# Rank counts summed on VectorE and block sums in bf16 inside a token tower: one kernel, another order of work

## The chip, the cores and the metric

One core of a Trainium2 chip runs the whole program in one launch. The metric is device time in microseconds (us) from the launch to the end. The core's engines each run their own instruction queue in order: TensorE (PE, with its weight loads shown as PEld), VectorE (DVE), ScalarE (ACT), GpSimd (POOL), and SyncE (SP), which here only starts DMA transfers. They meet through semaphores.

## The reference, cut to what matters

```python
h = tok(x)                              # embedding, one-head attention, layer norm: 64 sequences x 256 tokens x 256
h = h + attn(layernorm(h))              # 16 heads of 16, ALiBi, causal
xf = layernorm(h)
routed = argmax(xf @ router_w.T + router_b, axis=-1)           # one of 32 experts for each token
h = h + relu(relu(xf @ w1[routed] + b1[routed]) @ w2[routed] + b2[routed])
```

The kernel computes the last line only for the chosen expert. For that it sorts the tokens by expert: each token gets a row in a table `rows`, cut into blocks of 128 rows that belong to one expert each. The change lies in the arithmetic that gives a token its row.

## The kernel before, in words

**Rounds.** The 64 sequences of 256 tokens (two tiles of 128 partitions) pass through some 50 named steps. Each engine runs a fixed list of steps per round. A round belongs to the 16 heads of one sequence (called sequence 0 below); the other steps in it work on neighbouring sequences, written +1, +2, +3 (later sequences, whose token stage comes first) or -1, -2, -3 (earlier ones, which are being routed). The table `PLACES` gives each step of each engine a number; `plan` (L147) sorts by it modulo 16 and so writes each engine's list, in which nothing is overtaken at run time.

**Routing.** For each token `choose` makes a one-hot row over the 32 experts. `rank` (L1258) counts on TensorE, into one PSUM tile of 3 x 32 columns, how many earlier tokens chose each expert (the strictly triangular `tri` and the all-ones `ones` as weights, bf16), after a first float32 product with a single contraction row that copies `row_at` (each expert's next free row) into all 96 columns. `take_rank` (L959) copies the 96 columns to SBUF as `ranks`. From there VectorE goes through `over`, `fresh`, `fresh_two`, `beyond`, `diagonal` and `spread`; `before` (L1271) sums `spread` over 32 contraction rows on TensorE, in float32, so that every partition knows the next free block of the table; then come `gap`, `jump`, `carry`, `position`, `pick_rank`, `sum_rank`, `place` and `next_row`, which writes `row_at` for the next sequence. GpSimd's `next_limit` moves the limits on and its `place` scatters the rows by indirect DMA.

**Attention.** Per head, `scores` (L1202, two bf16 products), `weights` on VectorE (L869) and on ScalarE (L678), `turn` (L1212, three float32 transposes), `evacuate` (even heads on VectorE, odd ones on ScalarE) and, every four heads, `mix` (L1220), whose 16 products have weights of 32 columns.

**Waits that matter below.** `turn` waits for ScalarE's exponentials of the head, `scores` for VectorE's `weights` two heads back, `norm_turn` for VectorE's `norm2` and `tok_mix`, `before` for `spread`. `stats2` on VectorE waits for GpSimd's `affine` of the same sequence, which waits for VectorE's `norm1`.

After the last sequence a second phase runs the experts over the table's 160 blocks (from about 1885 us). It is the same in both kernels.

Of the kernel before, what the change touches and what calls it, by code (L numbers as in the profile page):

```python
# [17 lines left out]
E, HID = 32, 64  # L18
EPS = 1e-5
TT = T // P  # L20
# [14 lines left out]


PLACES = {
    "ids": dict(SP=-63.88491),
    "gather": dict(Pool=-45.14966),
    "embed": dict(Pool=-36.35669),  # L40
    "embed_turn": dict(ACT=-37.54829, PE=-37.28802),
    "tok_qk": dict(ACT=-35.47195, PE=-36.25401, DVE=-33.97014),
    "tok_v": dict(PE=-34.60842, DVE=-33.62399),
    "tok_scores": dict(PE=-34.11351),
    "tok_softmax": dict(DVE=-32.70942, ACT=-32.263),
    "tok_turn": dict(ACT=-31.58658, PE=-32.2327, DVE=-28.87599),
    "tok_mix": dict(PE=-29.78052, DVE=-29.05498),
    "tok_out": dict(PE=-28.60041, DVE=-27.93234),
    "stats1": dict(DVE=-25.92234),
    "aggregate1": dict(DVE=-25.32701),  # L50
    "rstd1": dict(Pool=-20.07159),
    "norm1": dict(DVE=-21.62913),
    "affine": dict(Pool=-14.70669),
    "residual": dict(Pool=-10.39685),
    "stats2": dict(DVE=-16.06665),
    "aggregate2": dict(DVE=-15.616),
    "rstd2": dict(Pool=-12.45069),
    "norm2": dict(DVE=-12.73421),
    "norm_turn": dict(PE=-12.36074, ACT=-12.6121),
    "project_q": dict(ACT=-10.45917, PE=-11.35717, DVE=-8.39454),  # L60
    "project_k": dict(PE=-9.3103, ACT=-8.21932, DVE=-5.42853),
    "project_v": dict(ACT=-6.29698, PE=-6.72953),
    "split_q": dict(Pool=-3.382),
    "split_k": dict(Pool=0.37401),
    "stack": dict(SP=-4.46441),
    "scores": dict(PE=-0.29063),
    "weights": dict(ACT=1.2426, DVE=1.08212),
    "turn": dict(PE=2.50407),
    "evacuate": dict(ACT=3.2083, DVE=3.50905),
    "mix": dict(PE=7.03043),  # L70
    "recip": dict(DVE=17.88372, Pool=20.88652),
    "take_mix": dict(ACT=18.97314),
    "recip_turn": dict(PE=19.09323),
    "scale_mix": dict(DVE=19.44819),
    "out2": dict(PE=19.83054),
    "hidden_rows": dict(DVE=21.50278),
    "stats3": dict(DVE=21.77277),
    "aggregate3": dict(DVE=22.3535),
    "rstd3": dict(Pool=31.03283),
    "norm3": dict(DVE=27.85198),  # L80
    "router_turn": dict(ACT=29.49514, PE=29.20933),
    "logits": dict(PE=31.61636),
    "add_bias": dict(DVE=33.02168),
    "find_top": dict(DVE=34.06331),
    "match_top": dict(DVE=34.98636),
    "number_matches": dict(DVE=35.25276),
    "find_first": dict(DVE=35.73559),
    "choose": dict(DVE=35.97722),
    "name_expert": dict(Pool=37.40075),
    "rank": dict(PE=38.26159),  # L90
    "take_rank": dict(DVE=38.97432),
    "over": dict(DVE=39.43487),
    "fresh": dict(DVE=39.99116),
    "fresh_two": dict(DVE=40.85312),
    "beyond": dict(DVE=40.0373),
    "diagonal": dict(DVE=41.88893),
    "spread": dict(DVE=42.51757),
    "before": dict(PE=43.46918),
    "gap": dict(DVE=43.99205),
    "jump": dict(DVE=44.97315),  # L100
    "carry": dict(DVE=44.67135),
    "position": dict(DVE=46.88019),
    "next_row": dict(DVE=48.57522),
    "next_limit": dict(Pool=49.13877),
    "pick_rank": dict(DVE=48.40933),
    "sum_rank": dict(DVE=49.49528),
    "place": dict(DVE=50.15709, Pool=52.93385),
}
QUADS = 4
BY_HEAD = ("scores", "weights", "turn", "evacuate")  # L110
# [17 lines left out]
def later(s, k=1):  # L128

    return s.n >= k  # L130
# [39 lines left out]
def build(nc, a):  # L170
# [4 lines left out]
    with ExitStack() as ctx:  # L175
        def sb(name, shape, dt=F32):
            return ctx.enter_context(nc.sbuf_tensor(name, shape, dt))
# [26 lines left out]
        tri = sb("tri", [P, P], BF16)  # L204
        ones = sb("ones", [P, P], BF16)
        rev = sb("rev", [P, TT, E])
        ones_f = sb("ones_f", [E, P])
        blank = sb("blank", [P, ROW])
        two_sequences = sb("two_sequences", [P, TT], I32)

# [1 line left out]
        ids = [sb(f"ids{i}", [P, TT], I32) for i in range(2)]  # L212
# [40 lines left out]
        onehot = sb("onehot", [P, TT, E], BF16)  # L253
        row_at, limit = sb("row_at", [P, E]), sb("limit", [P, E])
        over, fresh, blocks_new = (sb(n, [P, E]) for n in ("over", "fresh", "blocks_new"))
        gap, carry, limit_half, limit_step = (sb(n, [P, E]) for n in ("gap", "carry", "limit_half", "limit_step"))
        ranks = sb("ranks", [P, 3, E])
        beyond, position = sb("beyond", [P, TT, E]), sb("position", [P, TT, E])
        new_col, blocks_col = sb("new_col", [E, 1]), sb("blocks_col", [E, 1])
        diag, spread = sb("diag", [E, E]), sb("spread", [E, E])  # L260
        place_m = sb("place_m", [P, TT, E])
        place_f = sb("place_f", [P, TT])
        place_i = [sb(f"place_i{i}", [P, TT], I32) for i in range(2)]
# [1 line left out]
        before = sb("before", [E, E])  # L265
# [34 lines left out]
        ps_c = bank("ps_c")  # L300
# [26 lines left out]
        carry_ready, position_ready, row_ready = (sem(n) for n in ("carry_ready", "position_ready", "row_ready"))  # L327
        before_done, ranks_ready = sem("before_done"), sem("ranks_ready")
# [417 lines left out]
        def _(dve):  # L746
            v = nc.vector
# [4 lines left out]
                last = v.tensor_copy(bv_rep[:, i, :], col.to_broadcast([P, P]))  # L752
            last.then_inc(dve_const, 1)
            v.memset(ones[:], 1.0)
            v.memset(ones_f[:], 1.0)
            v.memset(blocks_col[:], 1.0)
            for i in range(2):
                v.memset(vpad[i][:], 0.0)
# [200 lines left out]
            def take_rank(s):  # L959
                dve.wait_ge(rank_done, s.n + 1)  # L960
                if later(s):
                    dve.wait_ge(position_ready, s.n)
                    dve.wait_ge(row_ready, s.n)
                v.tensor_copy(ranks[:].rearrange("p t e -> p (t e)"), ps_c[:, 0:3 * E]).then_inc(ranks_ready, 1)

            def over_limit(s):
                dve.wait_ge(ranks_ready, s.n + 1)
# [81 lines left out]
            def place(s):  # L1049
                dve.wait_ge(place_step, 2 * s.n + 2)  # L1050
                if later(s, 2):
# [55 lines left out]
        def _(pe):  # L1107
            m = nc.tensor
# [149 lines left out]
            def rank(s):  # L1258
                pe.wait_ge(onehot_ready, s.n + 1)
                pe.wait_ge(h2_ready, next_or_last(s))  # L1260
                if later(s):
                    pe.wait_ge(row_ready, s.n)
                dst = ps_c[:, 0:3 * E]
                m.matmul(dst, ones_f[0:1, :], row_at[0:1, None, :].to_broadcast([1, 3, E]), start=True, stop=False, skip_group_check=True)
                m.matmul(dst[:, 0:E], tri[:], onehot[:, 0, :], start=False, stop=False, skip_group_check=True)
                m.matmul(dst[:, E:2 * E], ones[:], onehot[:, 0, :], start=False, stop=False, skip_group_check=True)
                m.matmul(dst[:, 2 * E:3 * E], ones[:], onehot[:, 0, :], start=False, stop=False, skip_group_check=True)
                m.matmul(dst[:, 2 * E:3 * E], ones[:], onehot[:, 1, :], start=False, stop=True, skip_group_check=True)
                m.matmul(dst[:, E:2 * E], tri[:], onehot[:, 1, :], start=False, stop=True, skip_group_check=True).then_inc(rank_done, 1)

            def blocks_before(s):  # L1271
                pe.wait_ge(spread_ready, s.n + 1)
                pe.wait_ge(ranks_ready, s.n + 1)
                m.matmul(ps_c[:, 0:E], ones_f[:], spread[:], start=True, stop=True).then_inc(before_done, 1)

            run_iterations(pe, "PE", dict(embed_turn=embed_turn, tok_qk=tok_qk, tok_v=tok_v, tok_scores=tok_scores, tok_turn=tok_turn,
                                    tok_mix=tok_mix, tok_out=tok_out, norm_turn=norm_turn, project_q=project_q, project_k=project_k, project_v=project_v,
# [85 lines left out]
```

## Time and profile before

| | |
|---|---|
| median of 3 runs | 2125.22 us (2123.38 to 2131.89) |
| the profiled execution: its own time, its span | 2128.76 us, 2127.0 us |
| mean granted TensorE clock | 0.978 |
| busy: PE, DVE, ACT, POOL | 2023.0, 1887.2, 1675.3, 1362.7 us |

The span runs from the first to the last instruction. Busy time is the union of an engine's instructions; a matmul's record reaches to its modelled end, so records of neighbouring matmuls overlap, and what one costs TensorE is read from start to start. The same holds for short VectorE instructions.

### The profile page before, as it was taken

The numbers are of one execution on the slowest core, as the hardware profiler recorded it, in microseconds if no ns is written. First come the engines' busy times: TensorE is split into PE (matmuls) and PEld (weight loads), VectorE is DVE, ScalarE is ACT, GpSimd is POOL, SyncE is SP. The second block draws the span as 40 slices with busy tenths as digits, with TensorE's granted clock in tenths as the row PEclk, the third lists the DMA queues.
The fourth block names the chain that finished last, engine by engine and source line by source line (L and its number), as shares of the span: only waits on it lengthen the run. The fifth ranks groups of instructions, "written<-read, shape, count | busy, mean of one in ns | idle before, by whom it ended". The sixth has DMA issues, their size and how long they took to land.

```text
span 2127.0 us, 62676 instructions
## 1 busy us (share of the span) xinstructions
PE 2023.0 (95%) x16710; PEld 1659.0 (78%) x16710; DVE 1887.2 (89%) x8424; ACT 1675.3 (79%) x6113; POOL 1362.7 (64%) x1849
## 2 busy tenths in 40 slices
PE   4899999999999999999999999999999999839997
PEld 3688888888888888888888888888888887627775
DVE  3599999999999999999999999999999999846654
ACT  1588888888888888888888888888888888817775
POOL 4456666666666666666666666666666665327776
PEclk7899999999999999999999999999999999969998
DMA  7644343445545444445554444444555443244764
GB/s 195 101 78 89 79 89 85 85 84 92 89 89 86 86 84 86 85 82 91 89 89 89 86 85 86 83 88 84 91 87 91 87 81 69 49 96 133 209 208 140
DMA packets 195740, 206.02 MB, mean 97 GB/s; under 512 B 36663, under 2 KB 183102, under 8 KB 195393
## 3 DMA queue, kind: packets, MB, share of 16 engines
q1 hardware_dynamic: 175426, 151.11, 40.9%
q0 software_dynamic: 19968, 50.90, 7.2%
q8 instruction: 143, 2.34, 0.5%
q14 instruction: 203, 1.66, 0.4%
HBM read 45.53 MB, written 59.90 MB: 50 GB/s over the span
## 4 chain that ended last, share of the span: by engine, by line
PE 83%; issue 6%; POOL 3%; ACT 2%; DVE 2%; DMA 2%; SPq 1%; POOLq 0%; DVEq 0%; ACTq 0%
PE ps_t L1217 17%; PE ps_b L1126 13%; PE ps_y L1233 9%; PE ps_a L1133 8%; PE ps_c L1133 7%; PE ps_a L1126 5%; PE ps_s L1210 5%; PE ps_c L1120 3%; POOL out_dram L606 3%; PE ps_a L1175 3%; PE ps_s L1209 3%; PE ps_a L1120 3%; PE ps_b L1160 2%; PE ps_b L1120 1%; ACT pr L684 1%
## 5 line engine op out<-in xcount | busy, mean ns | idle before, releaser
L684 ACT ACTIVATE pr<-sc,nmax 128x128 f32<-128x128 f32 (+1 forms) x2048 | 910.7, 450 | 100.4 <-DVE nmax L876 95.1
L876 DVE CUSTOM_DVE_ANT_0 sc<-ps_s,alibi 128x128 f32<-128x128 f32 (+1 forms) x2048 | 635.7, 349 | 32.2 <-issue 20.4
L1217 PE MATMUL ps_t<-ident,pr 128*128 128x128 f32 x3072 | 520.5, 278 | 4.9 <-ACT pr L684 4.4
L1217 PEld LDWEIGHTS ps_t<-ident,pr 128*128 128x128 f32 x3072 | 360.9, 141 | 88.5 <-issue 24.8
L684 ACT ACTIVATION_READ_ACCUMULATOR pr<-sc,nmax 128x1 f32 x2048 | 396.9, 194 | 0.0
L887 DVE COPY w_room<-ps_t 128x384 f32<-128x384 f32 x512 | 280.4, 548 | 1.3 <-PE ps_t L1217 1.1
L694 ACT ACTIVATE w_room<-ps_t 128x384 f32<-128x384 f32 x512 | 249.0, 486 | 37.6 <-PE ps_t L1217 37.4
L1210 PE MATMUL ps_s<-kst,qst 96*128 96x256 bf16 x1024 | 277.4, 271 | 0.0
L1209 PE MATMUL ps_s<-kst,qst 96*128 96x128 bf16 x1024 | 227.1, 222 | 9.2 <-DMA kst<-part 5.3
L1233 PE MATMUL ps_y<-w_room,vpad 128*32 128x256 f32 (+1 forms) x4096 | 219.5, 332 | 1.8 <-ACT w_room L694 1.8
L595 POOL DMA_INDIRECT rows_dram<-h,place_i x128 | 132.8, 1037 | 76.1 <-POOL h L590 53.6
L548 POOL TENSOR_TENSOR h1b<-h,attn_bias 128x512 f32<-128x512 f32 x64 | 81.1, 1268 | 151.9 <-DVE h L907 151.9
L1233 PEld LDWEIGHTS ps_y<-w_room,vpad 128*32 128x32 f32 x4096 | 107.5, 109 | 86.6 <-issue 42.4
L555 POOL CAST part<-rest 128x512 bf16<-128x512 f32 x128 | 78.0, 610 | 143.7 <-issue 138.8
L876 DVE DVE_READ_ACCUMULATOR2_ANT nmax<- 128x1 f32 x2048 | 164.6, 80 | 0.3
L510 POOL DMA_INDIRECT x<-in_tok_emb_dram,ids x128 | 133.1, 1039 | 39.4 <-issue 29.4
L557 POOL TENSOR_TENSOR part<-rest,part 128x512 bf16<-128x512 f32 x128 | 148.6, 1161 | 10.3
L810 DVE BATCH_NORM_STATS2 bn<-h 128x6 f32<-128x256 f32 x384 | 137.0, 412 | 0.4 <-POOL h L542 0.3
L1126 PE MATMUL ps_a<-xnT,wq 128*128 128x256 f32 x512 | 123.1, 384 | 0.9 <-ACT xnT L651 0.9
L1133 PE MATMUL ps_c<-wo,ynT 128*128 128x256 f32 x512 | 121.3, 380 | 1.3 <-DVE ynT L900 1.3
L1126 PE MATMUL ps_b<-xnT,wk 128*128 128x256 f32 x512 | 122.2, 382 | 0.0
L1133 PE MATMUL ps_a<-wv,xnT 128*128 128x256 f32 x512 | 121.1, 379 | 0.0
(186 smaller groups left out, 4895.0 us busy)
## 6 DMA issues: line engine op xcount, KB each, us to landing
qst<-part SPq DMA_DIRECT2D x384, 128.0 KB
kst<-part SPq DMA_DIRECT2D x384, 128.0 KB
alibi<-rows_dram SPq DMA_DIRECT2D x160, 132.0 KB, 2.6
rows_dram<-blank SPq DMA_DIRECT2D x60, 264.0 KB
rows_dram<-blank SPq DMA_DIRECT2D x1, 5280.0 KB
x<-in_tok_emb_dram,ids POOLq DMA_INDIRECT x128, 3.0
rows_dram<-h,place_i POOLq DMA_INDIRECT x128, 2.6
w_room<-in_w_dram SPq DMA_DIRECT2D x1, 2048.0 KB
```

Of the source, the lines that this page charges most:

```text
L557: g.tensor_tensor(part[i][:, 2, :, :], rest[i][:], part[i][:, 1, :, :], ALU.subtract).then_inc(part3_ready, 1)
L684: last = s_.activation(pr[h % 2][:, c0:c1], sc[h % 2][:, c0:c1], ACT.Exp, bias=nmax[:, h % 2, t:t + 1], scale=-1.0, accum_out=sums[s.par][ ...
L694: s_.activation(prT[h % (2 * QUADS)], ps_t[1][:, 0:3 * P], ACT.Copy).then_inc(prT_odd, 1)
L876: last = v.tensor_tensor_reduce(out=sc[h % 2][:, c0:c1], in0=ps_s[h % 2][:, c0:c1], in1=alibi[:, head_of(h), c0:c1], scale=-(DH ** -0.5), ...
L887: v.tensor_copy(prT[h % (2 * QUADS)], ps_t[0][:, 0:3 * P]).then_inc(prT_even, 1)
L1120: last = m.transpose(dst[:, c * T + t * P:c * T + (t + 1) * P], src[:, t, c * P:(c + 1) * P], ident[:])
L1126: last = m.matmul(dst, w[c], xt[:, c, :], start=(c == 0), stop=(c == CC - 1))
L1133: last = m.matmul(dst[:, t * n:(t + 1) * n], xt[:, c, t * P:(t + 1) * P], w[:, c, :], start=(c == 0), stop=(c == CC - 1))
L1209: m.matmul(dst[:, 0:P], q[:, hd, 0:P], k[:, hd, 0:P], start=True, stop=True)
L1210: m.matmul(dst[:, P:3 * P], q[:, hd, P:2 * P], k[:, hd, :], start=True, stop=True).then_inc(scores_done, 1)
L1217: last = m.transpose(ps_t[h % 2][:, i * P:(i + 1) * P], pr[h % 2][:, i * P:(i + 1) * P], ident[:])
L1233: last = m.matmul(ps_y[rows, gr * T + half * P:(gr + 1) * T], w, probs[:, T:3 * P] if half else probs[:, 0:T], start=(odd == 0 and half == ...
```

## The change

Three edits. (1) `rank` no longer adds `row_at`: the one-row float32 product goes, the two products of `ones` with the first tile's one-hot become one of 64 columns (the one-hot read twice), and the wait for `row_ready` goes. `take_rank` becomes an addition of `row_at`, broadcast over three groups, to the 96 PSUM columns. (2) `spread` is written in bf16, and `before` multiplies it in bf16 by the first 32 rows of `ones`; `ones_f` is gone. (3) All numbers in `PLACES` are new.

```diff
-    "affine": dict(Pool=-14.70669),
-    "residual": dict(Pool=-10.39685),
+    "affine": dict(Pool=-17.72739),
+    "residual": dict(Pool=-8.53654),
...
-                v.tensor_copy(ranks[:].rearrange("p t e -> p (t e)"), ps_c[:, 0:3 * E]).then_inc(ranks_ready, 1)
+                v.tensor_tensor(ranks[:], ps_c[:, 0:3 * E].rearrange("p (t e) -> p t e", e=E), row_at[:, None, :].to_broadcast([P, 3, E]),
+                                ALU.add).then_inc(ranks_ready, 1)
...
             def rank(s):
                 pe.wait_ge(onehot_ready, s.n + 1)
                 pe.wait_ge(h2_ready, next_or_last(s))
-                if later(s):
-                    pe.wait_ge(row_ready, s.n)
                 dst = ps_c[:, 0:3 * E]
-                m.matmul(dst, ones_f[0:1, :], row_at[0:1, None, :].to_broadcast([1, 3, E]), start=True, stop=False, ...)
-                m.matmul(dst[:, 0:E], tri[:], onehot[:, 0, :], start=False, stop=False, ...)
-                m.matmul(dst[:, E:2 * E], ones[:], onehot[:, 0, :], start=False, stop=False, ...)
-                m.matmul(dst[:, 2 * E:3 * E], ones[:], onehot[:, 0, :], start=False, stop=False, ...)
+                m.matmul(dst[:, 0:E], tri[:], onehot[:, 0, :], start=True, stop=True, ...)
+                m.matmul(dst[:, E:3 * E], ones[:], onehot[:, 0, None, :].to_broadcast([P, TT, E]), start=True, stop=False, ...)
                 m.matmul(dst[:, 2 * E:3 * E], ones[:], onehot[:, 1, :], start=False, stop=True, ...)
                 m.matmul(dst[:, E:2 * E], tri[:], onehot[:, 1, :], start=False, stop=True, ...).then_inc(rank_done, 1)
...
-                m.matmul(ps_c[:, 0:E], ones_f[:], spread[:], start=True, stop=True).then_inc(before_done, 1)
+                m.matmul(ps_c[:, 0:E], ones[0:E, :], spread[:], start=True, stop=True).then_inc(before_done, 1)
```

What the new numbers do to each engine's list of one round (only stretches that differ; `w3` is `weights` of turn 3, `e4` `evacuate` of turn 4; other sequences in brackets):

```
PE     before  recip_turn(-1) tok_out(+2) turn1 norm_turn(+1) scores4 out2(-1)     after  recip_turn norm_turn turn1 scores4 tok_out out2
       before  project_q(+1) scores5 ... project_k(+1) scores7                      after  scores5 project_q ... scores7 project_k
       before  embed_turn(+3) mix1 before(-2) turn9 ... tok_scores(+3) turn12       after  embed_turn before mix1 turn9 ... turn12 tok_scores
ACT    before  w2 norm_turn(+1) e1                                                  after  norm_turn w2 e1
POOL   before  residual(+1) embed(+3) ... next_limit(-2) affine(+2)                 after  embed residual ... affine next_limit
SP     the same list
DVE before  w0 sum_rank(-3) e14(-1) recip(-1) find_top(-2) w1 place(-3) tok_mix(+2) match_top w2 tok_turn(+2) number_matches norm2(+1)
            scale_mix(-1) e0 find_first choose tok_out(+2) w3 w4 hidden_rows(-1) e2 stats3(-1) stats1(+2) w5 aggregate3 aggregate1
            take_rank(-2) w6 over e4 project_q(+1) fresh beyond w7 fresh_two w8 e6 diagonal w9 norm1(+2) spread project_k(+1) w10 e8
            norm3(-1) gap w11 carry jump w12 e10 tok_qk(+3) w13 tok_v(+3) position w14 tok_softmax(+3) e12 stats2(+2) w15
            aggregate2 pick_rank next_row(-2) add_bias(-1)
DVE after   w0 tok_turn(+2) recip(-1) place(-3) e14(-1) w1 next_row(-3) find_top norm2(+1) match_top tok_mix(+2) number_matches w2
            scale_mix(-1) find_first e0 w3 tok_out(+2) choose w4 stats1(+2) hidden_rows(-1) e2 aggregate1 w5 stats3(-1) w6
            take_rank(-2) e4 project_q(+1) over w7 aggregate3 fresh w8 fresh_two e6 w9 beyond diagonal norm3(-1) spread project_k(+1)
            w10 gap e8 w11 jump norm1(+2) carry position w12 e10 tok_qk(+3) w13 tok_v(+3) w14 stats2(+2) tok_softmax(+3) pick_rank
            e12 w15 aggregate2 sum_rank(-2) add_bias(-1)
```

## Rows read from the trace of the kernel before

**Rows 1.** The chain that ended last, shares of the span by engine.
```profile
PE 83%; issue 6%; POOL 3%; ACT 2%; DVE 2%; DMA 2%; SPq 1%; POOLq 0%; DVEq 0%; ACTq 0%
```

**Rows 2.** Stretches: start:end, us, then each engine's busy us (instructions), clock, DMA.
```profile
145.00:300.00 155.00, 155.00 (x1347) 129.73 (x1340) 150.45 (x701) 132.12 (x492) 104.00 (x144) 1.00 0.44 89
300.00:860.00 560.00, 559.38 (x4814) 466.79 (x4813) 543.09 (x2515) 474.91 (x1758) 374.08 (x518) 1.00 0.48 87
...
1420.00:1770.00 350.00, 348.93 (x2994) 290.91 (x2993) 339.52 (x1574) 296.03 (x1094) 233.04 (x323) 1.00 0.46 84
```

**Rows 3.** Who waited for whom, 300 to 1700 us: us in total, times, longest.
```profile
PEld ps_t L1217 <- ACT pr L684: 9.3, 50, 0.4
DVE sc L876 <- issue: 13.7, 45, 0.7
```

**Rows 4.** Timeline of TensorE around `rank`: start us, length us, what.
```profile
999.92 0.98 PE L1133 MATMUL ps_c<-router,xfT 128*128 128x32 f32 x8
...
1010.90 0.27 PE L1210 MATMUL ps_s<-kst,qst 96*128 96x256 bf16 x1
1011.01 0.49 PE L1217 MATMUL ps_t<-ident,pr 128*128 128x128 f32 x3
...
1011.40 0.27 PE L1210 MATMUL ps_s<-kst,qst 96*128 96x256 bf16 x1
1011.60 0.46 PE L1264 MATMUL ps_c<-row_at,ones_f 1*128 1x96 f32 x2
1011.99 0.19 PE L1265 MATMUL ps_c<-onehot,tri 128*128 128x32 bf16 x1
1012.03 0.18 PE L1266 MATMUL ps_c<-onehot,ones 128*128 128x32 bf16 x1
...
1012.13 0.53 PE L1217 MATMUL ps_t<-ident,pr 128*128 128x128 f32 x3
1012.49 1.89 PE L1126 MATMUL ps_b<-xnT,wk 128*128 128x256 f32 x8
...
1027.91 0.98 PE L1133 MATMUL ps_c<-router,xfT 128*128 128x32 f32 x8
```

**Rows 5.** Timeline of the weight loads at `rank` and `before`, columns as in rows 4.
```profile
1011.60 0.29 PEld L1264 LDWEIGHTS ps_c<-row_at,ones_f 1*128 1x128 f32 x2 [0.16 <-issue]
1020.35 0.29 PEld L1274 LDWEIGHTS ps_c<-spread,ones_f 32*128 32x128 f32 x2 [0.20 <-issue]
```

**Rows 6.** Timeline of TensorE around `before`, columns as in rows 4.
```profile
1020.36 0.40 PE L1274 MATMUL ps_c<-spread,ones_f 32*128 32x32 f32 x2
1020.69 0.55 PE L1217 MATMUL ps_t<-ident,pr 128*128 128x128 f32 x3
```

**Rows 7.** VectorE's forms, 300 to 1700 us: busy us, mean ns, idle before.
```profile
L822 DVE TENSOR_SCALAR xf<-h 128x256 f32<-128x256 f32 x100 | 76.8, 806 | 0.0
L822 DVE TENSOR_SCALAR xhat<-h,mv,rstd 128x256 f32<-128x256 f32 x100 | 36.6, 408 | 0.0
L971 DVE TENSOR_TENSOR over<-ranks,limit 128x32 f32<-128x32 f32 x50 | 33.8, 676 | 0.0
L964 DVE COPY ranks<-ps_c 128x96 f32<-128x96 f32 x50 | 12.5, 250 | 1.0
L927 DVE TENSOR_TENSOR lg<-ps_c,router_b 128x64 f32<-128x64 f32 x49 | 10.6, 216 | 0.0
L1029 DVE TENSOR_TENSOR carry<-fresh,gap 128x32 f32<-128x32 f32 x50 | 9.0, 180 | 0.0
```

**Rows 8.** Timeline of VectorE and GpSimd in the same round, columns as in rows 4.
```profile
1013.07 0.66 DVE L971 TENSOR_TENSOR over<-ranks,limit 128x32 f32<-128x32 f32 x1
1020.61 1.53 DVE L822 TENSOR_SCALAR xf<-h 128x256 f32<-128x256 f32 x2
...
1012.41 1.27 POOL L523 TENSOR_TENSOR xb<-x,tok_bias 128x512 f32<-128x512 f32 x1
1020.51 1.16 POOL L557 TENSOR_TENSOR part<-rest,part 128x512 bf16<-128x512 f32 x1
```

More of the change, by code:

```diff
@@ L37 @@
 PLACES = {
[L38 to L52, printed above, removed]
-    "affine": dict(Pool=-14.70669),
-    "residual": dict(Pool=-10.39685),
[L55 to L107, printed above, removed]
+    "ids": dict(SP=-77.71708),
+    "gather": dict(Pool=-49.02537),
+    "embed": dict(Pool=-41.0733),
+    "embed_turn": dict(ACT=-37.27982, PE=-37.36514),
+    "tok_qk": dict(ACT=-35.64399, PE=-35.90882, DVE=-34.33444),
+    "tok_v": dict(PE=-34.72327, DVE=-33.72897),
+    "tok_scores": dict(PE=-33.50359),
+    "tok_softmax": dict(DVE=-32.58368, ACT=-32.49613),
@@ new lines @@
+    "tok_turn": dict(ACT=-31.07899, PE=-31.76835, DVE=-30.95476),
+    "tok_mix": dict(PE=-30.35784, DVE=-29.4287),
+    "tok_out": dict(PE=-28.3105, DVE=-28.12302),
+    "stats1": dict(DVE=-26.80233),
+    "aggregate1": dict(DVE=-26.3206),
+    "rstd1": dict(Pool=-19.57325),
+    "norm1": dict(DVE=-19.7181),
+    "affine": dict(Pool=-17.72739),
+    "residual": dict(Pool=-8.53654),
+    "stats2": dict(DVE=-16.79338),
+    "aggregate2": dict(DVE=-16.10576),
+    "rstd2": dict(Pool=-15.3386),
+    "norm2": dict(DVE=-13.73039),
@@ new lines @@
+    "norm_turn": dict(PE=-13.05252, ACT=-13.07818),
+    "project_q": dict(ACT=-10.71177, PE=-10.88596, DVE=-8.31846),
+    "project_k": dict(PE=-9.41512, ACT=-8.88702, DVE=-5.1842),
+    "project_v": dict(ACT=-6.21704, PE=-6.71459),
+    "split_q": dict(Pool=-2.94955),
+    "split_k": dict(Pool=-2.18977),
+    "stack": dict(SP=-14.54919),
+    "scores": dict(PE=-0.44616),
+    "weights": dict(ACT=0.96135, DVE=0.82126),
+    "turn": dict(PE=2.4299),
+    "evacuate": dict(ACT=2.79216, DVE=3.52604),
@@ new lines @@
+    "mix": dict(PE=6.86754),
+    "recip": dict(DVE=17.09714, Pool=17.31051),
+    "take_mix": dict(ACT=18.65816),
+    "recip_turn": dict(PE=18.89102),
+    "scale_mix": dict(DVE=19.12905),
+    "out2": dict(PE=20.39822),
+    "hidden_rows": dict(DVE=21.38011),
+    "stats3": dict(DVE=22.7546),
+    "aggregate3": dict(DVE=23.82739),
+    "rstd3": dict(Pool=29.80434),
+    "norm3": dict(DVE=26.69377),
+    "router_turn": dict(ACT=29.58588, PE=28.60032),
+    "logits": dict(PE=31.49027),
+    "add_bias": dict(DVE=32.22099),
@@ new lines @@
+    "find_top": dict(DVE=34.07247),
+    "match_top": dict(DVE=34.26978),
+    "number_matches": dict(DVE=34.66365),
+    "find_first": dict(DVE=35.35112),
+    "choose": dict(DVE=36.72946),
+    "name_expert": dict(Pool=37.05845),
+    "rank": dict(PE=38.19023),
+    "take_rank": dict(DVE=39.08131),
+    "over": dict(DVE=39.74843),
+    "fresh": dict(DVE=40.24133),
+    "fresh_two": dict(DVE=41.22007),
+    "beyond": dict(DVE=41.84382),
+    "diagonal": dict(DVE=42.61704),
+    "spread": dict(DVE=42.72178),
@@ L108 @@
+    "before": dict(PE=42.72998),
+    "gap": dict(DVE=43.36454),
+    "jump": dict(DVE=44.24152),
+    "carry": dict(DVE=44.29342),
+    "position": dict(DVE=44.38501),
+    "next_row": dict(DVE=49.92952),
+    "next_limit": dict(Pool=46.94924),
+    "pick_rank": dict(DVE=47.50664),
+    "sum_rank": dict(DVE=48.12781),
+    "place": dict(DVE=49.26456, Pool=51.30035),
 }
@@ L206, in build @@
         rev = sb("rev", [P, TT, E])
-        ones_f = sb("ones_f", [E, P])
         blank = sb("blank", [P, ROW])
@@ L259, in build @@
         new_col, blocks_col = sb("new_col", [E, 1]), sb("blocks_col", [E, 1])
-        diag, spread = sb("diag", [E, E]), sb("spread", [E, E])
+        diag, spread = sb("diag", [E, E]), sb("spread", [E, E], BF16)
         place_m = sb("place_m", [P, TT, E])
@@ L754, in _ @@
             v.memset(ones[:], 1.0)
-            v.memset(ones_f[:], 1.0)
             v.memset(blocks_col[:], 1.0)
@@ L1260, in rank @@
                 pe.wait_ge(h2_ready, next_or_last(s))
-                if later(s):
-                    pe.wait_ge(row_ready, s.n)
                 dst = ps_c[:, 0:3 * E]
[L1264 to L1267, printed above, removed]
+                m.matmul(dst[:, 0:E], tri[:], onehot[:, 0, :], start=True, stop=True, skip_group_check=True)
+                m.matmul(dst[:, E:3 * E], ones[:], onehot[:, 0, None, :].to_broadcast([P, TT, E]), start=True, stop=False, skip_group_check=True)
                 m.matmul(dst[:, 2 * E:3 * E], ones[:], onehot[:, 1, :], start=False, stop=True, skip_group_check=True)
```

## The prediction

> **What bounds the kernel now.** I read the chain of waits first: TensorE holds 83% of the path, so only what TensorE stops doing, or has to wait for, can move the end [rows 1]. Then the table by stretches: from 145 to 1770 us TensorE is busy practically without a gap (155.00 of 155, 559.38 of 560) at granted clock 1.00, its upper level, and VectorE is busy 543.09 of 560, that is 97% [rows 2]. So there are two full engines, and the reader is to keep both in mind. The same router products of two neighbouring sequences start at 999.92 and 1027.91 us, so a round takes 28.0 us [rows 4]; 1625 us of saturated stretch are 58 rounds. The waits in 300 to 1700 us come third: in 50 rounds TensorE's weight loads wait 9.3 us for ScalarE's exponentials, 0.19 us a round, always the same one [rows 3]. Nothing else in a round holds it up.
>
> **What the change takes from TensorE.** A score product of 256 columns is followed by the next group 0.11 us later (1010.90 to 1011.01). The one before `rank` starts at 1011.40, so the next group could start at 1011.51; `rank` starts at 1011.60 and `turn` behind it at 1012.13, so `rank` costs 0.62 us a round [rows 4]. The five bf16 products take little of it (1011.99 to 1012.13, 0.04 then about 0.025 us each); the one-row product with its two float32 passes takes 0.39 us, and 0.09 us go in front of it. There the weight load starts only together with its product, after 0.16 us of idle time, and both passes' loads are 0.29 us long [rows 5]. `before`, with 32 rows, shows the same pattern (0.20 us idle, 0.29 us of loads). After the change four products of 128 rows are left. Lower bound 0.10 us (four at 0.025); upper bound 0.29 us, if the 0.16 us of idle time belongs to the waits and stays. I take 0.13 us, since the four remaining products look like the four bf16 ones that the row shows. Saved: 0.49 us a round, at least 0.33 and at most 0.52.
>
> The Trainium skill (TensorEngine Tiling (Array Packing), Key Properties) says that changing the tiling mode drains TensorE. The idle load of rows 5 agrees, 0.16 us; by that rule the gap goes with the one-row product, which is the value I take.
>
> `before` starts at 1020.36 and `turn` follows at 1020.69: 0.33 us, of which 0.29 us are the loads of the two float32 passes [rows 5, 6]. In bf16 there is one pass. Lower bound 0.03 us, as a full-height bf16 product; upper bound 0.33 us, since it still has 32 rows. I take half, 0.17 us, one pass of two; saved 0.16 us (0 to 0.30). It moves ahead of `mix` 1, so the changes of shape are the same three as before in another order: I cost that at nothing. Other swaps on TensorE (`norm_turn` and `turn` 1 ahead of `tok_out`; `scores` 5 and 7 ahead of the projections; `turn` 12 ahead of `tok_scores`) issue the same products; they cost only what they may come to wait for.
>
> Sum on TensorE: 0.49 + 0.16 = 0.65 us a round, a floor of 27.35 us (bounds 27.2 to 27.7). Over 58 rounds that is 38 us.
>
> **What VectorE must do in 27.35 us.** Busy time is 543.09/20 = 27.15 us a round [rows 2]. Part of this is being blocked: `over` takes 676 ns where `carry`, of the same shape, takes 180; the two normalizations `xf` average 806 ns where `xhat` takes 408 [rows 7]. In the timeline `over` (1013.07, 0.66 us) lasts as long as GpSimd's addition `xb` (1012.41 to 1013.68), and `xf` starts just behind the start of GpSimd's subtraction (1020.51 to 1021.67), whose end its first half has to await [rows 8]. Blocked time is 0.50 + 0.80 = 1.3 us, so the work itself is 25.85 us. The other 0.85 us of a round is waiting, 0.27 us of it at `weights` [rows 3], which can start no earlier than TensorE's scores; I take most of it to shrink with TensorE. So 25.85 + 1.3 leaves 0.2 us in the new floor: VectorE just keeps up if it is blocked no more than now.
>
> The Trainium skill (SBUF — State Buffer, SBUF: two separate sides) gives the rule: VectorE and GpSimd share a port pair as an exclusive lock, and a VectorE instruction with two SBUF inputs, or in a two-port mode, is fully blocked by a GpSimd instruction. The trace agrees, with 0.50 us on `over`. It is the rule that speaks against the new order: third rival.
>
> I laid out the new lists against each other, with spacings as the timelines show them. GpSimd's `embed` moves ahead of `residual`, into time in which GpSimd waited, so `xb` is over before `over` starts; `over` moves behind `project_q`, when GpSimd still waits for that result; `norm3` starts ahead of the second subtraction. Both blocks of today go. New ones: `choose` meets `embed`'s first addition (about 0.3 us), `fresh_two` the first subtraction (0.25 us), `jump` and `norm1` the second one (0.5 us). Together about 1.05 us, against 1.3. An addition in `take_rank` instead of the copy (250 ns for 96 columns) lies between the addition of 64 columns, 216 ns, and one and a half times that, 324 ns [rows 7]: -0.03 to +0.07 us, I take 0. `ones_f`'s one fill at the start: nothing.
>
> Four places have little room in this layout, each about 0.2 to 0.4 us: `tok_mix` in front of the earlier `norm_turn`; `weights` 5, now behind `stats1` and `hidden_rows`, in front of `scores` 7; `spread`, now behind `norm3`, in front of an earlier `before`; `stats2`, now ahead of `tok_softmax`, behind GpSimd's `affine` of a later `norm1`. What TensorE waits there stops all its queue. I allow 0.1 us a round for them together. Moves with room to spare: `next_limit` behind `affine` (its limits are read half a round later), `next_row` (read half a round later), `place` (its two scatters start earlier), `gather` (two transfers, needed a third of a round later). SP's list is the same, so no transfer of ids or stacked operands passes another. The waits for `row_ready` that go were long fulfilled.
>
> **Sum.** 28.0 - 0.65 + 0.1 = 27.45 us a round; 58 x 0.55 = 32 us. Fill, the drain from 1770 us on, and the expert phase stay as they are. The profiled execution took 2128.76 us and would take 2097; the median of the runs shown is 3.5 us lower, so 2093 us.
>
> **Rivals.** A change within 0.5% (10.6 us) could not be told from none with this kernel.
> *The products shrink less.* The 0.16 us in front of `rank` stays as a wait and `before` keeps its 0.33 us: 0.33 - 0.1 = 0.23 us a round, 13 us, 2112. For it: `rank` still has two waits, `before` still 32 rows. Against it: `turn` has two waits too and starts 0.11 us behind its neighbour [rows 4].
> *VectorE takes over.* TensorE's work shrinks, but VectorE, at 97%, does not finish earlier, because its waits stay 0.85 us and its blocks 1.3: a round of 28.0, 2125 us. For it: 0.2 us of room. Against it: `weights`, where the largest wait lies, reads TensorE's scores, which come earlier.
> *Blocked ports, slower.* The new order puts VectorE's two-input steps beside GpSimd's long instructions: `choose`, `fresh_two`, `jump` and `norm1` each blocked for 0.8 us, as much as `xf` now, would be 2.4 to 3.2 us instead of 1.3. With 25.85 us of work and 0.3 us of waits the round is then 28.55 at the lower figure: +0.55 us, 32 us, 2157. It decides above 1.2 us of blocks, cancels the gain at 1.85 and makes the kernel slower by more than 0.5% from 2.05. For it: the full lists meet differently than a layout by hand says. Against it: GpSimd is idle for 33% of the time (374.08 of 560 us busy), so most steps can miss it [rows 2].
> *The change does not do what it says* is not likely on TensorE: the float32 passes are removed in the code itself.
>
> **How the numbers follow.** Forecast (27.2 to 27.65 us a round, 2079 to 2106): 0.60. Products shrink less: 0.12. VectorE takes over: 0.15. Blocked ports: 0.13. Faster 0.72 (the first two), same 0.15, slower 0.13. The likeliest case alone reaches from 2079 to 2106; the range for 8 in 10 goes up through the second and third rival's own spread, to 2130, and leaves out the slower case and some 5% below 2078, where the `turn` wait would vanish too (0.19 x 58 = 11 us more).
>
> **What would show it.** `rank` from 0.62 to about 0.13 us between its neighbours, without idle time before its first load; `before` near 0.17 us; rounds of 27.45 us between router products; `over` near 180 ns and `xf` near 408. If TensorE shows gaps before `scores` 7, `norm_turn`, `before` or `tok_turn` of over 0.5 us in sum, or VectorE's `choose`, `jump` or `norm1` stand at 0.8 us and more, I am wrong, and the third or second rival holds. If `rank` still takes 0.3 us, the first does.

## The result, and the profile after

The changed kernel takes 2074.64 us (2074.34 to 2075.71, 4 runs); the kernel before, on the same chip, 2127.36 (2123.38 to 2131.89, 4 runs). The ratio is 0.9752, 95% interval 0.973 to 0.9775. The forecast of 2093 us had the direction and the mechanism right; the saving is 52.7 us where the sum had 32, and the time lies below the range.

The profiled execution took 2075.71 us with a span of 2074.0 (before 2128.76 and 2127.0). Steady rounds first. Timelines of TensorE: the router products of two sequences 35 rounds apart before, then 36 rounds apart after.

```profile
409.75 0.98 PE L1133 MATMUL ps_c<-router,xfT 128*128 128x32 f32 x8
...
1391.91 0.98 PE L1133 MATMUL ps_c<-router,xfT 128*128 128x32 f32 x8
```

```profile
424.18 0.98 PE L1132 MATMUL ps_c<-router,xfT 128*128 128x32 f32 x8
...
1405.57 0.98 PE L1132 MATMUL ps_c<-router,xfT 128*128 128x32 f32 x8
```

982.16 / 35 = 28.06 us a round before, 981.39 / 36 = 27.26 after: 0.80 us less, where 0.55 was forecast. TensorE around `rank` and `before` in the kernel after (answers to [rows 4, 6]):

```profile
1008.61 0.27 PE L1209 MATMUL ps_s<-kst,qst 96*128 96x256 bf16 x1
1008.72 0.18 PE L1261 MATMUL ps_c<-onehot,tri 128*128 128x32 bf16 x1
...
1008.83 0.53 PE L1216 MATMUL ps_t<-ident,pr 128*128 128x128 f32 x3
...
1015.73 0.60 PE L1119 MATMUL ps_a<-ident,x 128*128 128x128 f32 x4
1016.26 0.18 PE L1269 MATMUL ps_c<-spread,ones 32*128 32x32 bf16 x1
1016.38 0.86 PE L1232 MATMUL ps_y<-w_room,vpad 128*32 128x256 f32 x16
```

`rank` now starts 0.11 us behind the score product, as any neighbour does, and its four products are over 0.11 us later: 0.51 us saved of 0.62. `before` lasts 0.12 us instead of 0.33. Its weight load (answers to [rows 5]) still starts only together with its product, after 0.17 us of idle time:

```profile
1016.26 0.09 PEld L1269 LDWEIGHTS ps_c<-spread,ones 32*128 32x128 bf16 x1 [0.17 <-issue]
```

Who waited, 300 to 1700 us (answers to [rows 3]; us in total, times, longest), and a stretch (answer to [rows 2]):

```profile
DVE sc L874 <- issue: 37.7, 55, 1.1
DVE sc L874 <- PE ps_s L1209: 9.1, 42, 0.6
PEld ps_t L1216 <- issue: 30.7, 155, 0.2
PEld ps_t L1216 <- ACT pr L683: 1.1, 4, 0.3
```

```profile
300.00:860.00 560.00, 559.13 (x4866) 470.00 (x4868) 534.36 (x2587) 490.24 (x1810) 382.88 (x534) 1.00 0.53 90
```

VectorE, with a shorter round, is busy 95.4% and waits 37.7 us ahead of the scores line, before 13.7, without a releaser that the profile shows, and 9.1 us more for TensorE's scores: it now follows TensorE.

The turn's wait of 9.3 us in 50 rounds is listed with 1.1. The list leaves out idle times of 0.15 us and less, so the timeline has to be read at that turn, before (TensorE, then its load) and after:

```profile
1001.73 0.27 PE L1210 MATMUL ps_s<-kst,qst 96*128 96x256 bf16 x1
1001.95 0.55 PE L1217 MATMUL ps_t<-ident,pr 128*128 128x128 f32 x3
1001.94 0.31 PEld L1217 LDWEIGHTS ps_t<-ident,pr 128*128 128x128 f32 x3 [0.17 <-ACT pr L684]
```

```profile
998.99 0.27 PE L1209 MATMUL ps_s<-kst,qst 96*128 96x256 bf16 x1
999.15 0.55 PE L1216 MATMUL ps_t<-ident,pr 128*128 128x128 f32 x3
```

The turn's first product starts 0.22 us behind the score product before and 0.16 after, where a neighbour starts 0.11 behind. The means from 300 to 1700 us are 0.23 and 0.17; the load is idle 0.19 and 0.13. So the wait became shorter and did not vanish. The listed 0.19 us had cost TensorE 0.12 a round, and 0.06 of that came back.

VectorE's forms, 300 to 1700 us (answers to [rows 7]):

```profile
L820 DVE TENSOR_SCALAR xf<-h 128x256 f32<-128x256 f32 x104 | 37.5, 398 | 0.2
L1021 DVE TENSOR_TENSOR position<-beyond,gap 128x64 f32<-128x64 f32 x52 | 26.0, 500 | 0.0
L952 DVE TENSOR_TENSOR onehot<-rev,best 128x64 bf16<-128x64 f32 x51 | 17.9, 351 | 0.0
L1038 DVE TENSOR_TENSOR row_at<-ranks,carry 128x32 f32<-128x32 f32 x51 | 14.7, 289 | 0.0
L962 DVE TENSOR_TENSOR ranks<-ps_c,row_at 128x96 f32<-128x96 f32 x52 | 12.8, 247 | 0.0
L970 DVE TENSOR_TENSOR over<-ranks,limit 128x32 f32<-128x32 f32 x52 | 9.2, 176 | 0.0
```

Three of these had no block before, and are new ones now (the kernel before, same stretch):

```profile
L954 DVE TENSOR_TENSOR onehot<-rev,best 128x64 bf16<-128x64 f32 x50 | 11.2, 224 | 1.7
L1022 DVE TENSOR_TENSOR position<-beyond,gap 128x64 f32<-128x64 f32 x50 | 10.5, 211 | 0.0
...
L1039 DVE TENSOR_TENSOR row_at<-ranks,carry 128x32 f32<-128x32 f32 x49 | 9.0, 183 | 0.0
```

Both old blocks (1.3 us) are gone; the new ones are 0.29 at `jump`, 0.13 at `choose` and 0.11 at `next_row`, 0.53 us together. Each of the three runs beside a GpSimd instruction in nearly every round and ends 0.05 to 0.08 us behind that one's end (medians).

### The profile page after: what moved, and what is told of

It reads as the page before. It is cut to its first block, busy times and chain, and to the rows that moved or that the text cites. A ratio compares the mean times of both kernels' runs of the same rounds, so it can differ in the third digit from the quotient of the medians.

```text
span 2074.0 us, 62163 instructions
## 1 busy us (share of the span) xinstructions
PE 1968.5 (95%) x16454; PEld 1625.6 (78%) x16454; DVE 1815.6 (88%) x8423; ACT 1677.0 (81%) x6113; POOL 1359.2 (66%) x1849
## 4 chain that ended last, share of the span: by engine, by line
PE 83%; issue 7%; POOL 4%; DMA 2%; DVE 2%; ACT 1%; SPq 1%; POOLq 0%; DVEq 0%; ACTq 0%
PE ps_t L1216 17%; PE ps_b L1125 13%; PE ps_y L1232 9%; PE ps_a L1132 8%; PE ps_c L1132 8%; PE ps_a L1125 5%; PE ps_s L1209 5%; PE ps_c L1119 3%; POOL out_dram L605 3%; PE ps_s L1208 3%; PE ps_a L1174 3%; PE ps_a L1119 3%; PE ps_b L1159 3%; PE ps_b L1119 1%; PE ps_t L1295 1%
## 5 line engine op out<-in xcount | busy, mean ns | idle before, releaser
L683 ACT ACTIVATION_READ_ACCUMULATOR pr<-sc,nmax 128x1 f32 x2048 | 401.7, 196 | 0.0
L808 DVE BATCH_NORM_STATS2 bn<-h 128x6 f32<-128x256 f32 x384 | 142.9, 412 | 0.2
L536 POOL TENSOR_TENSOR xg<-xhat,gamma 128x512 f32<-128x512 f32 x64 | 82.5, 1289 | 50.8 <-DVE xhat L820 50.8
```

Source lines behind the costliest of these rows:

```text
L683: last = s_.activation(pr[h % 2][:, c0:c1], sc[h % 2][:, c0:c1], ACT.Exp, bias=nmax[:, h % 2, t:t + 1], scale=-1.0, accum_out=sums[s.par][ ...
```

## The experiments

All ratios are to runs of the kernel before on the same chip in the same batch (its median was 2125 to 2129 us). The round is the mean between router products from about 400 to 1400 us; "old order" is the table `PLACES` of before.

| run | us | ratio (95%) | round, us |
|---|---|---|---|
| e1 both products, old order | 2096.72 | 0.9868 (0.9851 to 0.9884) | 27.57 |
| e2 old products, new order | 2119.36 | 0.9974 (0.9964 to 0.9984) | 27.97 |
| e3 `rank` alone, old order | 2107.47 | 0.9909 (0.9892 to 0.9926) | 27.86 |
| e4, e12 `before` over 128 rows | 2073.33, 2068.04 | 0.9755 (0.9734 to 0.9776), 0.9723 (0.9709 to 0.9737) | 27.17, 27.20 |
| e5 one-row product added | 2086.32 | 0.98 (0.9784 to 0.9816) | 27.48 |
| e6 full-height product added | 2076.24 | 0.9754 (0.9737 to 0.977) | 27.28 |
| e7 VectorE load, changed kernel | 2094.29 | 0.9844 (0.9827 to 0.986) | 27.56 |
| e8 VectorE load, kernel before | 2130.63 | 1.0016 (0.9998 to 1.0034) | 28.11 |
| e9 e1 and `over` moved | 2092.82 | 0.9831 (0.9815 to 0.9848) | 27.49 |
| e10 e1 and `embed` moved | 2090.73 | 0.9824 (0.9808 to 0.984) | 27.46 |
| e11 e9 and `norm3` moved | 2117.5 | 0.9951 (0.9936 to 0.9967) | 27.94 |
| e13 VectorE's, GpSimd's lists new | 2080.38 | 0.9785 (0.9765 to 0.9806) | 27.30 |
| e14 TensorE's, ScalarE's lists new | 2145.61 | 1.0087 (1.0061 to 1.0112) | 28.32 |
| e15 the changed kernel again | 2075.61 | 0.9754 (0.9732 to 0.9777) | 27.26 |

**e1 to e3: products and order apart.** e1 is the changed kernel with the old table, e2 the kernel before with the new one, e3 is e1 with `before` in float32 again.

```diff
 # e1 (against the changed kernel)
-    "over": dict(DVE=39.74843),
+    "over": dict(DVE=39.43487),
...
 # e3 (against e1)
-                m.matmul(ps_c[:, 0:E], ones[0:E, :], spread[:], start=True, stop=True).then_inc(before_done, 1)
+                m.matmul(ps_c[:, 0:E], ones_f[:], spread[:], start=True, stop=True).then_inc(before_done, 1)
```

> Both product edits in the old order of work. Theory A (TensorE's work sets the round, the order adds the rest): rank 0.62 to 0.11 us and before 0.33 to about 0.12 us, so 0.72 us a round if VectorE, blocked as before (over, xf), keeps up: a round of 27.3 us, 58 rounds, 42 us off, about 2084 us; fill unchanged (first rank product near 141 us). Theory B (the order is what lets VectorE keep up; in the old order it is blocked 1.3 us and becomes the bound): the round stays above 27.7 us, at most 17 us off, 2108 us or more.

> The new order of work with the old products. Theory A: TensorE keeps its 28.0 us of work a round and loses only the wait at turn (0.1 to 0.19 us) and the slow fill (5.5 us): 6 to 11 us plus 5.5 us off, 2110 to 2116 us. Theory B (the order carries most of the gain): 25 us or more off, 2100 us or less.

> The edit of rank and take_rank alone, old order, before still in float32. Theory A: 0.51 us a round, 30 us off, about 2097 us, 12 us above the kernel with both products edited. Theory B (VectorE takes over in the old order): not over 17 us off, 2108 us or more.

The order alone saves 0.09 us a round, the products in the old order 0.49, both 0.80. So the products' 0.72 us (0.51 + 0.21) come through whole only in the new order: 27.97 - 27.26 = 0.71. In the old order new waits take the rest. e1 lies between its two theories, and e2 saved less than either of its two had. e3 nearly meets its second one: `rank` alone brings only 0.20 of its 0.51 us in the old order, and `before` then adds 0.29, more than its own 0.21. Waits in e1, 300 to 1700 us, and its stretch:

```profile
PEld ps_s L1208 <- DVE nmax L874: 15.8, 51, 1.0
PEld ps_t L1216 <- ACT pr L683: 11.6, 53, 0.4
```

```profile
300.00:860.00 560.00, 558.23 (x4825) 463.82 (x4822) 549.87 (x2566) 480.23 (x1790) 382.24 (x529) 1.00 0.53 89
```

`scores` now waits for VectorE, which is busy 98.2%. In the kernel before:

```profile
PEld ps_s L1209 <- DVE nmax L876: 2.0, 4, 0.6
```
The prediction's second rival holds for part of the gain, but in the old order only.

**e4 and e12: the load gap at `before`.** `spread` is padded with zeros to 128 rows, so that the product has the full shape.

```diff
-                m.matmul(ps_c[:, 0:E], ones[0:E, :], spread[:], start=True, stop=True).then_inc(before_done, 1)
+                m.matmul(ps_c[:, 0:E], ones[:], spread[:], start=True, stop=True).then_inc(before_done, 1)
```

> The changed kernel with before made a product of 128 rows (spread filled up with zero rows). Theory that a product of fewer than 128 rows costs by its shape, through a weight load that cannot run ahead: before's 0.09 us in front and most of its 0.12 us go, mix behind it gets its own 0.09 us back; 0.09 us a round, 5 us off, about 2069 us. Rival (the gap belongs to before's semaphore waits): no difference, 2074 to 2076 us.

> The changed kernel with the product for `before` over all 128 rows (the spread padded with zeros), timed again with more rounds. Theory (a product over 32 of the rows still leaves a gap of 0.09 us in front of it, and TensorE sets the pace): 0.09 us a round, 5 us less than the changed kernel, a ratio of about 0.973. Rival (the gap is taken up by the turn's wait, which came back): no difference, 0.975.

TensorE in e12:

```profile
711.52 0.60 PE L1120 MATMUL ps_a<-ident,x 128*128 128x128 f32 x4
711.96 0.18 PE L1270 MATMUL ps_c<-spread,ones 128*128 128x32 bf16 x1
```

711.52 to 711.96 is 0.44 us, in the changed kernel 0.53 (1015.73 to 1016.26): the 0.09 us go with the 32-row shape. The rounds are 0.06 to 0.09 us shorter. By the whole time e4 (0.9755) is level with the changed kernel's two ratios (0.9752, 0.9754) and e12 (0.9723) lies ahead of them, with intervals that overlap, so the size of the gain is not settled. In e12's list the turn seems to wait for ScalarE again:

```profile
PEld ps_t L1217 <- issue: 21.1, 106, 0.3
PEld ps_t L1217 <- ACT pr L683: 10.9, 54, 0.3
```

Together these are 32.0 us in 160 times; in the changed kernel the same two lines are 31.8 us in 159 times. Only the name differs. Nearly all of the renamed ones (51) stand at another turn, the one behind `mix` 1, whose load is idle 0.20 us in both kernels; the turn shown above starts 0.17 us behind its score product in both (means).

**e5 and e6: shape or type?** One bf16 product at the head of `rank`, into columns that nobody reads, with 1 contraction row (e5) or 128 (e6).

```diff
+                m.matmul(ps_c[:, 3 * E:4 * E], ones[0:1, :], onehot[0:1, 0, :], start=True, stop=True, skip_group_check=True)
...
+                m.matmul(ps_c[:, 3 * E:4 * E], ones[:], onehot[:, 0, :], start=True, stop=True, skip_group_check=True)
```

> The changed kernel with one bf16 product of a single contraction row and 32 columns more at the head of rank, into PSUM columns that nothing reads. Theory (the one-row shape, not float32 alone, made the old rank dear: a weight load that cannot run ahead, and a change of shape back): rank grows by 0.17 to 0.25 us a round, 10 to 15 us on the whole, about 2087 us. Rival (the two float32 passes were the whole price): one more bf16 product is 0.03 us a round, 2 us, about 2077 us.

> The same extra bf16 product with 128 contraction rows. Both theories: 0.025 to 0.04 us a round, about 2 us, 2076 to 2078 us.

TensorE in e5, then e5's load, then TensorE in e6:

```profile
715.67 0.27 PE L1209 MATMUL ps_s<-kst,qst 96*128 96x256 bf16 x1
715.87 0.18 PE L1261 MATMUL ps_c<-onehot,ones 1*128 1x32 bf16 x1
715.99 0.19 PE L1262 MATMUL ps_c<-onehot,tri 128*128 128x32 bf16 x1
```

```profile
715.87 0.09 PEld L1261 LDWEIGHTS ps_c<-onehot,ones 1*128 1x128 bf16 x1 [0.16 <-issue]
```

```profile
706.98 0.27 PE L1209 MATMUL ps_s<-kst,qst 96*128 96x256 bf16 x1
707.08 0.18 PE L1261 MATMUL ps_c<-onehot,ones 128*128 128x32 bf16 x1
707.11 0.18 PE L1262 MATMUL ps_c<-onehot,tri 128*128 128x32 bf16 x1
```

The full-height product costs 0.03 us, the one-row product 0.09 in front and 0.12 itself; the rounds grow by 0.02 and 0.21 us, the ratio by 0.0002 and 0.0048 (0.4 and 10 us). Against the removed one-row product (0.48 us, [rows 4]) this leaves 0.27 us for float32 with its second pass and 96 columns. So the gap belongs to the shape, not to `rank`'s waits: the first rival's assumption is refuted. The Trainium skill (TensorEngine Tiling (Array Packing), Key Properties) says that changing the tiling mode drains TensorE; the gap at the one-row product agrees, though no row shows the mode itself.

**e7 and e8: has VectorE room?** Two statistics instructions (about 0.35 us each, result unread) in `add_bias` and `choose`, in the changed kernel and in the kernel before.

```diff
+                v.bn_stats(extra[:], gamma[:, 0, :])
```

> The changed kernel with two further VectorE instructions in each round (statistics over 256 columns into a tile that nobody reads, one ahead of the sum with the router's bias, one ahead of the choice; about 0.35 us each from start to start, 0.7 us a round). Theory (in the changed kernel VectorE has room: it waits about 0.7 us a round for the scores and 1.2 us in all, and TensorE sets the pace): the round grows by 0.2 us at most, the whole by 12 us at most, and VectorE's waits ahead of the scores line shrink from 36 us to about 10. Rival (VectorE only just keeps up, as the prediction had it): the round grows by 0.5 to 0.7 us, the whole by 29 to 41 us.

> The kernel before with the same two VectorE instructions. Theory (in the old order VectorE has less room, since GpSimd holds it up by 1.3 us a round, but TensorE's round of 28.0 still sets the pace): 0.1 to 0.4 us a round, 6 to 23 us, with waits of scores for nmax as in the old order with both product edits. Rival (VectorE has the same room in both kernels): the same growth as in the changed kernel.

Of the 0.7 us, the kernel before takes up nearly all (0.05 us a round, within what its rounds vary); the changed one grows by 0.30 us, the whole by 20 us. Both theories missed e7, and e8 came in below. One of e7's forms, and one of its waits:

```profile
L955 DVE TENSOR_TENSOR onehot<-rev,best 128x64 bf16<-128x64 f32 x51 | 32.0, 627 | 0.0
```

```profile
PEld ps_s L1211 <- DVE nmax L875: 6.5, 21, 0.3
```

The load also moved `choose` further under a GpSimd instruction (351 to 627 ns), so VectorE got 1.0 us more, not 0.7, and 0.7 of it was absorbed. From start to start of TensorE's products nearly all of the loss lies at `rank` (0.07 us in front of it, 0.13 behind) and at the turn after it (0.09), the first steps behind `choose`. VectorE has room in the changed kernel, but less than its 1.2 us of idle time suggest. Why the kernel before, with the busier VectorE, takes the load better is open.

**e9 to e11: the two blocks.** All with both products in the old order, one more list value changed in each:

```diff
 # e9: over behind the take of the projected queries
-    "over": dict(DVE=39.43487),
+    "over": dict(DVE=39.7),
 # e10: GpSimd's embed ahead of residual
-    "embed": dict(Pool=-36.35669),
+    "embed": dict(Pool=-41.0733),
-    "residual": dict(Pool=-10.39685),
+    "residual": dict(Pool=-8.53654),
 # e11 (on top of e9): xf ahead of the keys' remainder
-    "norm3": dict(DVE=27.85198),
+    "norm3": dict(DVE=26.5),
```

> Both product edits in the old order, with one step of one engine moved: over on VectorE behind project_q, as the new order has it. Theory (in the old order over, blocked 0.63 us by GpSimd's addition xb, makes weights late for scores and so gives back part of what TensorE saved): over near 180 ns, the 0.24 us wait of scores goes, a round of 27.57 us falls to about 27.35, 12 to 14 us off, about 2084 us. Rival (the loss is spread over the whole order): less than 4 us off, 2093 us or more.

> Both product edits in the old order, with one step of GpSimd moved: embed ahead of residual, VectorE's list as it was. Theory: xb is over before over starts, so over is near 180 ns here too and the same 12 to 14 us go, about 2084 us, unless embed's additions now meet another step of VectorE. Rival (where over stands in VectorE's list is what matters, not GpSimd): no change, 2095 to 2099 us.

> Both product edits in the old order, and on VectorE two list values moved: the comparison with the limit (over) behind the take of the projected queries, as in the run before, and now the third normalisation (xf) ahead of the keys' remainder (norm3 27.85 to 26.5), so that GpSimd's second subtraction no longer runs beside it. Theory (what holds the old order back is VectorE held up by GpSimd, at over and at xf alone): xf falls from 806 to about 400 ns, the turn's wait of 0.32 us a round goes, the round falls from 27.49 to about 27.2 and the whole by 12 to 17 us, to about the changed kernel's 0.975 of before. Rival (the turn waits because of the order of ScalarE's own work, which this doesn't change): the turn's wait stays at 0.2 to 0.3, the round falls by 0.1 at most and the whole by 6 us at most.

Unblocking `over` either way removes the wait of `scores` (1.8 and 0.4 us instead of 15.8) and brings 0.08 and 0.11 us a round, half of what their first theories had; the turn's wait grows (16.6 and 16.5 us, in e1 11.6). In e11 `xf` is free as well, and the round is 0.45 us longer: theory and rival both missed. Its forms from 395 to 1400 us, then one `beyond` on VectorE and the GpSimd instruction beside it:

```profile
L1034 DVE TENSOR_TENSOR beyond<-ranks,position 128x64 f32<-128x64 f32 x36 | 43.7, 1214 | 0.0
L820 DVE TENSOR_SCALAR xf<-h 128x256 f32<-128x256 f32 x72 | 26.3, 406 | 0.0
L1028 DVE TENSOR_TENSOR carry<-fresh,gap 128x32 f32<-128x32 f32 x36 | 17.0, 472 | 0.0
```

```profile
737.58 1.27 DVE L1034 TENSOR_TENSOR beyond<-ranks,position 128x64 f32<-128x64 f32 x1
```

```profile
737.50 1.26 POOL L541 TENSOR_TENSOR h<-xg,beta 128x512 f32<-128x512 f32 x1
```

The block of 0.8 us at `xf` came back as 0.97 at `beyond` (247 ns in e9) and 0.29 at `carry` (181), between two `weights` steps; `turn` waits 22.1 us on its loads, and `tok_turn` 15.0, for ScalarE. In this case moving one step past a long GpSimd instruction pushed two others under the next ones.

**e13 to e15: the lists crossed.** Both products in all three. e13 takes VectorE's and GpSimd's numbers from the new table and TensorE's and ScalarE's from the old one, e14 the reverse, e15 is the changed kernel.

```diff
 # e13 (against the changed kernel), one step as an example
-    "tok_turn": dict(ACT=-31.07899, PE=-31.76835, DVE=-30.95476),
+    "tok_turn": dict(ACT=-31.58658, PE=-32.2327, DVE=-30.95476),
```

> Both product edits, VectorE's and GpSimd's lists as in the changed kernel, TensorE's and ScalarE's as before. Theory (the 0.25 us a round that the old order leaves beyond the changed kernel's round come from VectorE and GpSimd meeting at over and xf): over and xf at 180 and 400 ns, no waits of scores or turn, a round of about 27.26 and a ratio of about 0.975. Rival A (the turn's wait is in the order of TensorE and ScalarE): round 27.4 to 27.5 with the turn's wait of 0.2 to 0.3, ratio 0.981 to 0.984. Rival B (the four lists only fit together): a round above 27.57 and a ratio above 0.987.

> Both product edits, TensorE's and ScalarE's lists as in the changed kernel, VectorE's and GpSimd's as before. Theory (VectorE and GpSimd): over and xf stay near 810 ns, the waits of scores for nmax stay, round 27.5 to 27.6, ratio 0.985 to 0.987. Rival A (the order of TensorE and ScalarE): the turn's wait goes, a round of 27.3 to 27.4, ratio 0.978 to 0.981. Rival B (the four lists only fit together): a round above 27.57 and a ratio above 0.987.

> The changed kernel once more, beside its two crossed forms. Theory (the difference of 5.5 us up to the first rank is that one execution's clock): the ratio 0.973 to 0.977 again, the first rank anywhere from 134 to 140 us, the round 27.26. Rival (the new order shortens the fill): the first rank at 136.5 again or earlier.

e13 comes within 0.04 us a round of the changed kernel: the lists of VectorE and GpSimd carry 0.27 of the 0.31 us that the old order cost. The wait of `scores` (15.8 us in e1) is down to 0.2 us, but the turn's wait is as long as in the kernel before, as rival A had it (its product starts 0.22 us behind the score product in the mean). So the lists of VectorE and GpSimd alone do not shorten it. e14 is slower than the kernel before, and there its rival B holds, that the four lists only fit together. The turn's wait in e13, then the waits in e14:

```profile
PEld ps_t L1216 <- ACT pr L683: 10.3, 57, 0.3
```

```profile
PEld ps_s L1208 <- DVE nmax L874: 28.8, 97, 0.9
PEld ps_b L1119 <- DVE xn L820: 21.8, 50, 0.6
PEld ps_t L1216 <- ACT pr L683: 18.2, 52, 0.4
```

`norm_turn` is earlier on TensorE there, but VectorE's `norm2` is not, and `over` (839 ns) and `xf` (808) stay blocked. The prediction had named `norm_turn` as a place with little room. TensorE's and ScalarE's lists are worth 0.04 us behind VectorE's, and cost 0.75 without them. The sum of blocks does not decide: e9 (0.8 us, at `xf`) has a round of 27.49, e13 (0.9 us, at `fresh_two`, `jump`, `choose` and `next_row`) 27.30. A reading that fits these rows, but that no run tested by itself: what counts is whether a block stands ahead of a `weights` step that TensorE is about to need.

## Why the prediction missed

The profiled execution was forecast at 2097 us and took 2075.71. From the first `rank` product with `tri` to the last one (63 rounds) it took 1737.0 us before (141.86 to 1878.86) and 1689.0 after (136.35 to 1825.35): 48.0 us less, where the sum had 58 x 0.55 = 32. The first `rank` comes 5.5 us earlier, where nothing was forecast; the part behind the last one is 0.5 us longer. 16 + 5.5 - 0.5 is the miss, to within 0.3 us.

**Right: the mechanism and most sizes.** `rank` was to save 0.49 us, and saved 0.51; the idle load in front of it went with the one-row product. `before` was to save 0.16 and saved 0.21: half of 0.33 was too cautious, the bf16 product over 32 rows is 0.12 us, and 0.09 us of gap stayed in front of it. Together 0.72 instead of 0.65. `over` at 176 and `xf` at 398 ns are as forecast, `take_rank` as an addition costs the same (247 against 250 ns).

**Wrong: the term for the order of work.** This step failed: the sum added 0.1 us a round for waits at four places with little room, since VectorE was left only 0.2 us of room, and it set what the order takes away at nothing. The runs showed a gain in place of that loss. The order alone saves 0.09 us (e2), and none of the four places shows a wait of note (`norm_turn` 1.2, `scores` 0.6 and `before` 0.3 us in all between 300 and 1700 us). VectorE has 1.2 us of idle time in the new round instead of 0.2. The layout by hand gave new blocks of 1.05 us; they are 0.53, since `fresh_two` (196 ns) and `norm1` meet nothing and `jump` is blocked 0.29 us. Per round, 0.10 us of allowance, 0.09 of order and 0.07 of products make up the 0.25 between 0.55 and 0.80, to within 0.01. The order was treated as a risk to the gain, not as a gain, though [rows 3, 8] showed the wait and the two blocks that it takes away.

The prediction kept 5% below its range for the case that the turn's wait vanishes, 0.19 us a round. That case did not come: the 0.19 us are the idle time of a weight load, TensorE's products were 0.12 us late by it, and 0.06 of that came back. The rest of e2's 0.09 is at `scores`, whose few longer waits (2.0 us on the loads) the prediction passed over with "nothing else in a round holds it up". e1 against e13 shows that the waits of `scores` in e1 go with the lists of VectorE and GpSimd. Which steps shorten the turn's wait stays open: e9, e10, e11 and e13 each left it.

**Wrong: the count of rounds.** 58 were taken from the saturated stretch; 63 rounds lie between the first and the last `rank`. At 0.76 us these five are worth 4 us. They matter for the range: the measured round of 27.26 us lies inside the forecast's 27.2 to 27.65, near its lower end, and the time fell below the 2079 us that go with it through these rounds and the fill. (The upper end would be 2105 us by the same sum, not 2106.)

**Not the change: the fill.** The start of the profiled executions, before, after and e15 (columns as in [rows 2]):

```profile
0.00:75.00 75.00, 39.74 (x130) 28.87 (x130) 24.01 (x75) 11.68 (x28) 34.33 (x59) 0.77 0.68 161
```

```profile
0.00:75.00 75.00, 36.98 (x142) 26.77 (x143) 25.78 (x85) 13.11 (x34) 34.80 (x59) 0.88 0.75 176
```

```profile
0.00:75.00 75.00, 38.84 (x130) 28.25 (x130) 25.07 (x74) 11.69 (x28) 33.86 (x58) 0.86 0.68 162
```

The first `rank` came at 141.86, 136.35 and 139.32 us: the same kernel differs by 3 us, as e15's theory had it. Over all profiled executions it lies from 134.76 to 141.86 us with the old lists (before, e1, e3, e8, and e9 to e11 with their moves) and from 134.00 to 139.88 with the new ones (after, e2, e4 to e7, e12, e15), so the order does not set it. The mean granted clock of this stretch differs too, 0.77 to 0.88 in these three; why one execution starts faster than another is open.

**The rivals.** "The products shrink less" falls by e5, e6 and the rows at `rank`. "VectorE takes over" is what e1 shows in the old order: 0.23 us of 0.72 lost. "Blocked ports, slower" did not come with this order. e11 shows that blocks can give back most of the products' gain: 1.26 us at `beyond` and `carry` in place of 0.8 at `xf`, and a round 0.45 us longer than e9's. e14 is slower than before by 0.9%, but its blocks at `over` and `xf` are those of e1; there TensorE's and ScalarE's new lists wait for VectorE's steps in their old places. In e11 VectorE's two-input `beyond` starts 0.08 us behind GpSimd's addition and ends 0.09 us behind its end (738.85 and 738.76 us). By the Trainium skill (SBUF — State Buffer, SBUF: two separate sides) a VectorE instruction with two SBUF inputs waits for the whole GpSimd instruction that holds the shared ports; this row agrees.

## What to carry to other kernels

When two engines are nearly full, a shorter bound engine pays out only as far as the order lets the second one follow: cost an edit of the order as a possible gain, by the waits and blocks that it removes, not only as a risk. Read what a wait costs from start to start of the products, and look at the timeline before calling it gone: here a weight load's 0.19 us of idle time made the product 0.12 late, and a list that leaves out the short ones showed the remaining wait as none. Cost a product by its shape as well as its columns, since a single product of another height can cost more than several full ones. Count rounds from the first event of a kind to the last, and let the fill vary.

## What the runs showed that was not expected

- A bf16 product over one contraction row costs 0.21 us among full-height ones, a full one 0.03 (e5, e6); over 32 rows it still has 0.09 us in front of it, which goes when it is padded to 128 (e12).
- Freeing VectorE's most blocked step made the kernel 25 us slower (e9 to e11): `beyond` went from 247 to 1214 ns.
- A list of waits can name a new culprit where nothing changed: e12 lists ten times the changed kernel's waits of `turn` for ScalarE (10.9 against 1.1 us), but with the ones that have no releaser the sums are 32.0 and 31.8 us.
